# Ordering GpSimd's normalisation of head B behind VectorE's of head A in the first attention

## The edit

GpSimd waits for one more semaphore before the multiply of head B: `normA_done`, which VectorE raises when it has multiplied head A of the same unit. Nothing else changes.

```diff
                 pool.wait_ge(rec0_done, 2 * s + 2)
+
+                pool.wait_ge(normA_done, s + 1)
                 factor = rsum[1][:, b, :].rearrange("p (i o) -> p i o", o=1).to_broadcast([P, 2, L])
                 pool.tensor_tensor(probs[1][b][:], probs[1][b][:], factor, ALU.mult).then_inc(normB_done, 1)
```

## What the kernel has to compute

```python
rq = q + r_w_bias[None, :, :, None]
score = jnp.einsum('bndi,bndj->bnij', rq, k) * SCALE
prob = jax.nn.softmax(score, axis=-1)
attn_vec = jnp.einsum('bnij,bndj->bndi', prob, v)
...
attn_out = jnp.einsum('od,bdl->bol', Wo, attn_vec) + bo[None, :, None]
```

## Baseline

| | |
|---|---|
| time, median of 2 runs | 273.36 us (272.27 to 274.45) |
| time of the profiled execution | 273.29 us |
| its span on the profiled core, the slowest of 8 | 271.2 us (all cores: 266.2 to 271.2) |
| TensorE matmul busy | 249.1 us, 92% |
| VectorE busy | 213.3 us, 79% |
| ScalarE busy | 200.8 us, 74% |
| GpSimd busy | 97.3 us, 36% |
| granted TensorE clock, profiled core | 0.987 |

### One profiled run, no edit

One profiled execution on the slowest core, in us unless ns is written; L12 is line 12 of the kernel. 1 busy time (PEld: TensorE's weight loads), 2 busy tenths in 40 slices (PEclk: granted clock), 3 DMA queues, 4 the chain that ended last, 5 costly groups with the idle time before them and its releaser, 6 DMA issues.

```text
span 271.2 us, 5660 instructions; the slowest of 8 cores (266.2 to 271.2 us)
## 1 busy us (share of the span) xinstructions
PE 249.1 (92%) x1902; PEld 225.5 (83%) x1902; DVE 213.3 (79%) x465; ACT 200.8 (74%) x509; POOL 97.3 (36%) x82
## 2 busy tenths in 40 slices
PE   7688887999899988899999999999979999999896
PEld 6677765878787866678989999999969999998795
DVE  1499699999999998755946888895857899986632
ACT  4595998789788994755797776977648799965580
POOL 2253463333323445152563332444424345520100
PEclk9799999999999999999999999999979999999999
DMA  6887271637624173251456423355642447400001
GB/s 140 268 224 191 106 221 45 196 88 189 179 76 132 46 223 123 80 161 73 157 180 210 150 85 88 137 166 151 122 155 80 156 140 174 118 0 4 0 2 39
DMA packets 12636, 34.38 MB, mean 127 GB/s; under 512 B 1632, under 2 KB 3392, under 8 KB 12608
## 3 DMA queue, kind: packets, MB, share of 16 engines
q1 hardware_dynamic: 12176, 32.45, 40.5%
q10 hardware_dynamic: 432, 1.57, 2.1%
HBM read 29.54 MB, written 0.28 MB: 110 GB/s over the span
## 4 chain that ended last, share of the span: by engine, by line
PE 39%; DVE 36%; ACT 11%; issue 9%; DMA 5%; SPq 1%; ACTq 0%; DVEq 0%
PE bank L146 10%; PE bank L148 9%; PE bank L147 9%; DVE pA L836 5%; DVE short_lo L709 4%; PE bank L1145 3%; DVE nmaxA L823 3%; DVE pTA L747 3%; DVE nmaxB L823 2%; ACT v_sb L647 2%; PE bank L1064 2%; DMA raw<-in_w 2%; DMA u_raw<-in_u 2%; PE bank L1055 2%; DVE k0lB L725 2%
## 5 line engine op out<-in xcount | busy, mean ns | idle before, releaser
L433 POOL TENSOR_TENSOR short_lo<-raw,short_hi 128x576 fp32r<-128x576 f32 (+1 forms) x34 | 47.8, 1408 | 66.6 <-ACT short_hi L493 66.6
L433 POOL TENSOR_TENSOR long_lo<-raw,long_hi 128x576 fp32r<-128x576 f32 x17 | 25.6, 1505 | 44.2 <-ACT long_hi L493 43.9
L493 ACT ACTIVATE short_hi<-raw 128x1024 fp32r<-128x1024 f32 (+1 forms) x34 | 34.3, 1011 | 1.8 <-DMA raw<-in_w_halves 1.4
L647 ACT ACTIVATE v_sb<-bank,c_nmax 128x129 f32<-128x129 f32 x64 | 23.0, 366 | 14.1 <-DVE c_nmax L896 13.7
L457 POOL TENSOR_TENSOR pB<-pB,rsumB 128x512 f32<-128x512 f32 x16 | 18.0, 1123 | 31.8 <-DVE rsumB L832 31.8
L709 DVE TENSOR_TENSOR short_lo<-raw,short_hi 128x448 fp32r<-128x448 f32 (+1 forms) x34 | 25.5, 751 | 3.1 <-ACT short_hi L493 2.7
L146 PE MATMUL bank<-q0A,long_hi 128*128 128x256 f32 x64 | 20.8, 324 | 2.5 <-DVE v_sb L737 2.3
L836 DVE TENSOR_SCALAR pA<-pA,rsumA 128x256 f32<-128x256 f32 x32 | 22.3, 740 | 0.0
L799 DVE TENSOR_SCALAR v_sb<-v_sb,c_rsum 128x128 f32<-128x128 f32 x64 | 21.4, 375 | 1.1
L588 ACT ACTIVATE pA<-bank,nmaxA 128x256 f32<-128x256 f32 x32 | 14.9, 470 | 9.1 <-DVE nmaxA L823 9.0
L523 ACT ACTIVATE k_sb<-bank,small 128x256 f32<-128x256 f32 x32 | 13.5, 475 | 9.6 <-PE bank L148 9.4
(11 more groups left out here) (167 smaller groups left out, 907.8 us busy)
## 6 DMA issues: line engine op xcount, KB each, us to landing
raw<-in_w SPq DMA_DIRECT2D x47, 512.0 KB, 4.2
raw<-in_w_halves SPq DMA_DIRECT2D x4, 256.0 KB, 5.0
k0hA<-k0hA SPq DMA_DIRECT2D x8, 128.0 KB, 2.2
k0hB<-k0hB SPq DMA_DIRECT2D x8, 128.0 KB, 2.3
k0lA<-k0lA SPq DMA_DIRECT2D x8, 128.0 KB, 2.2
k0lB<-k0lB SPq DMA_DIRECT2D x8, 128.0 KB, 2.5
v_sb<-shift_dram ACTq DMA_DIRECT2D x2, 512.0 KB, 4.3
u_raw<-in_out_biases SPq DMA_DIRECT2D x6, 128.0 KB, 4.6
```

What stands on the lines that cost most here:

```text
L433: pool.tensor_tensor(lo[:, cut], raw_of(piece)[:, cut], hi[:, cut].bitcast(F32), ALU.subtract).then_inc(split_lo_pool, 1)
L493: act.activation(hi[:, cut], raw_of(piece)[:, cut], ACT.Copy).then_inc(split_hi_act, 1)
L647: ins = act.activation(cp[u % 3][:, b, :], SB[u % 2][:, 256 * b:256 * b + P + 1], ACT.Exp, bias=c_nmax[:, u % 3, b:b + 1], accum_out=c_sum ...
```

## Measured

The kernel now needs 2.6% less time.

The changed kernel takes 266.26 us (median of 11 runs, 265.26 to 267.3), the kernel before 273.71 us (10 runs). That is 7.45 us less. The ratio is 0.9738 with a 95% interval of 0.9715 to 0.976, faster by 2.6%. The granted clock is the same on both dies of each kernel (medians 0.991 before, 0.987 after), and the faster kernel has the lower one, so it does not explain the gain.

The account below looks back on a forecast made before the run. VectorE was taken as the tightest engine of the first attention, with TensorE setting the pace after some 4 to 5 of the 13.6 us freed. Sum: 273.4 - 4.6 = 268.8 us, range 265.8 to 272.2.

Parts of the forecast that it names:

- the likeliest class, within 2%: Whole kernel: the time changes by no more than 2% either way, given a chance of 0.61.
- the second multiply was shut out until GpSimd ended: First attention: VectorE's second head A multiply cannot reach SBUF until GpSimd's head B multiply ends; longest 1134 ns, alone 332.
- the pair would take 0.55 us and VectorE get back 13.6 us: First attention: VectorE's two head A multiplies per unit take 0.85 us less, giving back 13.6 us in 16 units.
- the collision would be removed and not moved: First attention: GpSimd's later multiply meets VectorE's copy of transposed head A from PSUM, which keeps its usual 0.69 us.
- head B, some 0.6 us later, would not hold TensorE: First attention: head B is ready some 0.6 us later, but TensorE fetches it only after the next scores and a projection.
- TensorE's idle time would cap the gain: First attention: TensorE idles 0.6 us per slice over 7 to 8 slices, so only some 4 to 5 us are recovered.

## Afterwards

### Why the prediction was right, and where it was short

The kernel went from 273.71 to 266.26 us, 7.45 us less, because VectorE, the engine that paced the first attention, no longer stands still behind GpSimd's multiply of head B. The pair of multiplies of head A fell from 1.40 to 0.62 us, each within 0.02, in all 16 units. That is shown from both sides. With the old order, but GpSimd's multiply cut to 16 of 256 columns of each half, the pair was as short as after the change and the kernel took 266.17 us. With the new order, but 0.80 us of other work on VectorE in each unit, the pair stayed short and the kernel took 274.14 us, against 273.22 for the kernel before, run beside it.

The forecast was 268.8 us within 265.8 to 272.2, with 0.36 on faster by over 2%. Cause and direction were right and the time lay in the range, 0.5 us from its fast end, but the gain was put at 4.6 us and was 7.45, and the likeliest class, within 2%, did not come. Point by point:

- That the second multiply was shut out until GpSimd ended: right. Its durations of up to 1134 ns are gone, the longest is 355, and they also go when GpSimd's multiply is merely cut short, with the old order.
- That the pair would take 0.55 us and VectorE get back 13.6 us: nearly. It took 0.62, which gives 12.5 us. The 0.20 us for the second multiply stood on no row and was too low (and 0.33 + 0.20 is 0.53, not 0.55); the pair ends 0.62 us after its start, each multiply lasting 0.35.
- That the collision would be removed and not moved: right for the copy from PSUM, which kept 0.69 us beside GpSimd's 1.04 us. Missed was that VectorE's weight splits, which read two SBUF tiles, would meet GpSimd's more often: 27.3 us in place of 25.5, 1.8 us given back. It did not decide the time, as VectorE gained more (10.6 us) than arrived.
- That head B, some 0.6 us later, would not hold TensorE: right. GpSimd's start moved from 0.10 to 0.16 us behind the pair's start to 0.76, and the run that left most of head B's multiply out was no faster (266.17 us).
- That TensorE's idle time would cap the gain: right as a mechanism, wrong in size, and this is the step that failed. The idle time was taken as 0.6 us per 12 us slice from two slices (1.0 and 0.2), over 7 to 8 slices. From 33 to 114 us, the stretch the prediction named, there are 6.75 slices, and the two it took were not typical: the slices nearer to both ends of the stage had 1.4 to 2.1 us idle. Over the whole stage, 21 to 114 us, TensorE had been busy 84.09 of 93.0 us, so 8.9 us were idle. After the change 1.7 us were idle in the 87 us from 21 to 108 (85.27 busy), which is 7.2 us less, close to the measured gain. These 1.7 us all lie before 45 us, and VectorE is still busy 11.77 of 12 us from 33 to 45.

The slices of the kernel before at both ends of the stage and the sum over it (stretch in us; busy us and count of PE, PEld, DVE, ACT and POOL; then granted clock, DMA share and GB/s):

```profile
21.00:33.00 12.00, 9.91 (x70) 8.76 (x69) 9.14 (x17) 9.20 (x25) 5.09 (x4) 1.00 0.52 156
33.00:45.00 12.00, 10.57 (x76) 7.98 (x76) 11.81 (x23) 10.38 (x27) 6.80 (x6) 1.00 0.53 155
...
93.00:105.00 12.00, 10.43 (x78) 8.44 (x77) 11.39 (x22) 9.67 (x28) 5.11 (x4) 1.00 0.48 155
105.00:114.00 9.00, 7.51 (x59) 6.21 (x60) 7.74 (x15) 5.47 (x17) 3.55 (x3) 1.00 0.36 119
sum 93.00, PE 84.09 PEld 69.15 DVE 86.84 ACT 75.44 POOL 37.24; mean PE 10.51 PEld 8.64 DVE 10.85 ACT 9.43 POOL 4.66
```

That TensorE is now the limit for most of the stage is shown by the run that took still more from VectorE: with head A's multiply cut to 16 of 256 columns of each half, VectorE's busy time fell by another 3.1 us (202.7 to 199.6) and the kernel took 265.96 us, not told apart from 266.26.

The Trainium skill, in the page "SBUF — State Buffer", section "Who interferes with whom", says that VectorE and GpSimd share one pair of SBUF ports as an exclusive lock. A VectorE instruction contends for it if it runs in a two-port mode, which `tensor_scalar` can enter, or if it has two SBUF inputs while GpSimd's instruction reads SBUF. By that rule the multiply of head A (a `tensor_scalar` from SBUF to SBUF) can be held by GpSimd and the weight split (two SBUF inputs) should be, while a copy from PSUM, outside those modes, should not. The traces agree in all three: the multiply took up to 1134 ns against 332, the split 1150 against 630, and the copy its usual 690. The same section says "Issue order, not op shape, decides who blocks." The trace agrees where the order was turned: with GpSimd starting 0.16 us after the pair of multiplies, and so ahead of most of the second, the pair took 1.40 us, and with both ahead of GpSimd 0.62.

### What to carry to other kernels

When the longest duration of an instruction is three times its shortest with the same shape (here 1134 and 332 ns), look for the other engine whose instruction ends just before it does. Where VectorE and GpSimd both work on SBUF tiles and one of them paces the stage, try to let that one go first with a semaphore, and to put the other's beside instructions that read PSUM. Here the other engine's result could come some 0.5 us later at no measurable cost: with most of its multiply left out the kernel took 266.17 us, not less than 266.26 by more than the spread of the runs. To bound how much of the freed time arrives, add up the idle time of the next tightest engine over the whole stage, not over a few slices: here 8.9 us, of which 7.2 came.

### What the runs showed of the hardware

In these traces the engine that had begun was not stopped, and it could be either. In the changed kernel one GpSimd multiply met a VectorE subtraction over two SBUF tiles (`c_lo`):

```profile
84.54 0.68 DVE L845 TENSOR_TENSOR c_lo<-c_raw,c_hi 128x512 fp32r<-128x512 f32 x1
...
84.77 1.36 POOL L459 TENSOR_TENSOR pB<-pB,rsumB 128x512 f32<-128x512 f32 x1 [3.32 <-DVE pA L838]
```

The subtraction kept its length (0.68 us, as in the kernel before), and GpSimd's multiply took 1.36 instead of 1.04 us. In the run that released GpSimd by the first multiply, GpSimd's record even starts 0.03 us ahead of the subtraction's:

```profile
84.41 0.62 DVE L839 TENSOR_SCALAR pA<-pA,rsumA 128x256 f32<-128x256 f32 x2
84.91 1.62 POOL L460 TENSOR_TENSOR pB<-pB,rsumB 128x512 f32<-128x512 f32 x1 [3.31 <-DVE pA L839]
84.94 0.68 DVE L848 TENSOR_TENSOR c_lo<-c_raw,c_hi 128x512 fp32r<-128x512 f32 x1
```

Here too GpSimd was the one that waited, 1.62 us against 1.04. It came while VectorE's second multiply was still running (to 85.03), and the subtraction behind that multiply went ahead of it as well. That is one case: it shows that the record that starts first need not be the one that has the access.

How long does the first one hold the other? GpSimd's multiply alone takes 1.04 us, so what it takes beyond that is its wait. In the two cases above it waited 0.32 and 0.58 us, to 85.09 and 85.49, and the subtraction's record ends 0.13 us later, at 85.22 and 85.62. In the kernel before, at 47.61, it waited 0.11 us, to 47.72, and VectorE's first multiply (0.35 us from 47.50) ends 0.13 us later. So an estimate from these three is that VectorE's record goes on some 0.13 us after GpSimd can start. It would explain why an overlap of 0.11 us with the end of the second multiply cost GpSimd nothing.

In the other direction VectorE's instruction does not run its full length after GpSimd's record ends. A held multiply, 0.35 us alone, ended 0.14 to 0.16 us after it, and the held subtraction at 78.38, 0.63 us alone, 0.48 us after it. That a first part of each had passed before the wait fits this, and no run tests it. The ends of GpSimd's records may also be rough.
